# Rebuilding the front of a transformer block with adaptive layer norm: weight quantisation moved behind attention, modulation folded into the weights, GpSimd for the third bf16 part

**Profiler page.** How to read it: one execution, slowest core, us unless ns; L and a number is a source line. 1 busy time by engine, 2 the same in 40 slices (tenths; PEclk the granted TensorE clock), 3 DMA queues, 4 the chain that set the end, 5 groups by cost and what they waited for, 6 DMA issues and landing times. The chain is left out here.

```text
span 1399.9 us, 43842 instructions
## 1 busy us (share of the span) xinstructions
PE 1262.3 (90%) x18822; PEld 750.2 (54%) x18822; DVE 1185.0 (85%) x2228; ACT 753.5 (54%) x1036; POOL 276.7 (20%) x319
## 2 busy tenths in 40 slices
PE   4277847899999999999999999999986999999998
PEld 1144522455556565555565565555533666666665
DVE  3878859899999999999999999999807988888885
ACT  2345620567666677666676666776781333333332
POOL 2411132110200100101101001001103333333332
PEclk8589975899999999999999999999996999999999
DMA  6036592321311310401401301300002111111100
GB/s 167 0 102 201 171 180 41 57 47 23 74 36 23 84 29 19 94 19 30 93 9 42 81 8 46 78 9 11 7 6 53 31 46 34 45 34 45 34 27 19
DMA packets 115188, 75.26 MB, mean 54 GB/s; under 512 B 75336, under 2 KB 108106, under 8 KB 115018
## 3 DMA queue, kind: packets, MB, share of 16 engines
q1 hardware_dynamic: 111306, 69.57, 21.0%
q10 hardware_dynamic: 3712, 3.15, 0.8%
HBM read 47.13 MB, written 25.56 MB: 52 GB/s over the span
## 5 line engine op out<-in xcount | busy, mean ns | idle before, releaser
L881 DVE TENSOR_REDUCE part_max<-banks 128x1 f32<-128x512 f32 (+3 forms) x1120 | 700.4, 671 | 56.3 <-PE banks L825 34.2
L919 ACT ACTIVATE probs<-banks 128x1024 f32<-128x1024 f32 (+3 forms) x640 | 542.0, 896 | 308.4 <-PE banks L838 307.6
L820 PE MATMUL banks<-k_in,q_in 96*32 96x512 bf16 (+3 forms) x5120 | 450.0, 360 | 39.2 <-DVE part_max L881 14.7
L838 PE MATMUL banks<-q_in,k_in 99*32 99x512 bf16 (+3 forms) x5120 | 346.5, 349 | 3.1 <-ACT probs L919 2.2
L795 PE MATMUL banks<-probs,v_in 128*32 128x256 f32 (+2 forms) x4608 | 335.5, 368 | 3.7 <-POOL probs L971 3.1
L820 PEld LDWEIGHTS banks<-k_in,q_in 96*32 96x32 bf16 x5120 | 144.9, 97 | 167.9 <-DVE part_max L881 59.2
L971 POOL TENSOR_SCALAR_AFFINE_SELECT probs<-probs 128x512 f32<-128x512 f32 x128 | 81.2, 634 | 735.9 <-ACT probs L919 735.9
L838 PEld LDWEIGHTS banks<-q_in,k_in 99*32 99x32 bf16 x5120 | 128.4, 97 | 100.2 <-ACT probs L919 14.8
L795 PEld LDWEIGHTS banks<-probs,v_in 128*32 128x32 f32 x4608 | 132.2, 110 | 87.6 <-POOL probs L971 8.5
L825 PE MATMUL banks<-mask_q,identb 128*32 128x128 bf16 x2048 | 110.0, 226 | 0.0
L1336 PE MATMUL banks<-wdT_g,h2T 128*128 128x256 f32 (+1 forms) x384 | 94.8, 389 | 4.3 <-ACT h2T L1268 4.3
(11 more groups left out here) (138 smaller groups left out, 1162.3 us busy)
## 6 DMA issues: line engine op xcount, KB each, us to landing
q_in<-q_parts SPq DMA_DIRECT2D x48, 192.0 KB, 3.8
k_in<-k_parts SPq DMA_DIRECT2D x48, 192.0 KB, 3.7
q_parts<-parts SPq DMA_DIRECT2D x16, 384.0 KB, 2.9
k_parts<-parts SPq DMA_DIRECT2D x16, 384.0 KB, 5.7
v_quads<-vs SPq DMA_DIRECT2D x32, 128.0 KB, 4.0
v_stage<-v_quads SPq DMA_DIRECT2D x8, 512.0 KB, 4.7
y_quads<-ys SPq DMA_DIRECT2D x32, 128.0 KB, 2.1
yt<-y_quads SPq DMA_DIRECT2D x32, 128.0 KB, 2.3
```

The costliest lines, as they stand in the source:

```text
L820: mm = pe.matmul(banks[c:c + STRIP, bank, at:at + keys], q_in[0:KR, first + i, q0 + c:q0 + c + STRIP], k_in[0:KR, first + i, j * GT:j * GT ...
L838: mm = pe.matmul(sT[c:c + STRIP, h, lo:GT], k_in[:, buf * QUAD + h, kt * P + c:kt * P + c + STRIP], q_in[:, buf * QUAD + h, qb * GT + lo:( ...
L881: dve.reduce_max(part_max[:, qb % 2, h0:h0 + nh, t, j:j + 1], banks[:, bank, 0:nh * keys].rearrange("p (h k) -> p h k", h=nh), AX.X).then_ ...
L919: act.activation(probs[:, s % 2, 2 * p:2 * p + 2, lo:GT], sT[:, 2 * p:2 * p + 2, lo:GT], ACT.Exp)\
```

**Old kernel.**

- time, median of 3 runs: 1401.44 us (1400.17 to 1402.02)
- the profiled execution's own time, and its span: 1402.4 us, 1399.9 us
- TensorE matmul busy: 1262.3 us (90%)
- VectorE busy: 1185.0 us (85%)
- ScalarE busy: 753.5 us (54%)
- GpSimd busy: 276.7 us (20%)
- mean DMA rate: 54 GB/s

**Computes.**

```python
mod = (silu(c) @ wmod).reshape(2, 6, 1, 256)            # c: 2 x 256, wmod: 256 x 1536
sa, ca, ga, sb, cb, gb = (mod[:, i] for i in range(6))
ga, gb = ((2 * (g >= 0) - 1) * maximum(abs(g), 0.25) for g in (ga, gb))
h = layernorm(x) * (1 + ca) + sa                        # x: 2 x 2048 x 256
q, k, v = split(h @ w_attn + b_attn, 3)                 # 16 heads of 16
x = x + ga * (causal_attention(q, k, v) @ w_proj + b_proj)
h = layernorm(x) * (1 + cb) + sb
x = x + gb * ffn(h)     # silu(Q(h) Q(w_gate)') * (Q(h) Q(w_up)'), then Q(.) Q(w_down)'; 704 hidden
# Q: blockwise FP4 quantise and dequantise, blocks of 16; w_gate, w_up: 704 x 256, w_down: 256 x 704
```

**Change tried.**

`setup_phase` and `qkv_phase` become one `front_phase`. It loads only the two modulation rows that it needs, computes them as columns, folds 1 + ca into the projection weights and sa into the biases, and is unrolled over its eight units, now all of batch 0 first. ScalarE no longer writes a float32 copy of q and k (`full`); VectorE forms the rest from PSUM, and GpSimd forms the third part. The load of the first group's q and k parts is spread over the last units. The four other modulation rows are computed in the ramp. Quantising the FFN weights goes to the last attention group, on VectorE and GpSimd alone, with two sets of scratch tiles where there were three; the row of the projection bias is made behind it on GpSimd; the transposes of the weights go to the start of the FFN stage.

The core of the diff:

```diff
-        setup_phase(nc, kept, x, w_attn, b_attn, w_proj, b_proj, w_gate, w_up, w_down, c, wmod)
...
-            qkv_phase(nc, kept, x, qs_dram, ks_dram, v_dram)
-            attention_phase(nc, kept, qs_dram, ks_dram, v_dram, y_dram, neg_dram)
+            front_phase(nc, kept, x, w_attn, b_attn, w_proj, b_proj, c, wmod, qs_dram, ks_dram, v_dram)
+            attention_phase(nc, kept, wmod, w_gate, w_up, w_down, qs_dram, ks_dram, v_dram, y_dram, neg_dram)
         ffn_phase(nc, kept, x, y_dram, out)
...
-def quant_magic(act, tiles, n):
-    act.activation(tiles["big"][:, 0:n], tiles["xn"][:, 0:n], ACT.Abs, scale=BELOW)
-    return act.activation(tiles["xk"][:, 0:n], tiles["xn"][:, 0:n], ACT.Copy, scale=TIES_DOWN)
+def quant_magic(dve, chain, tiles, n):
+    chain(dve.tensor_scalar(tiles["xk"][:, 0:n], tiles["xn"][:, 0:n], -BELOW, None, ALU.mult))
+    chain(dve.scalar_tensor_tensor(out=tiles["big"][:, 0:n], in0=tiles["xn"][:, 0:n], scalar=BELOW,
+                                   in1=tiles["xk"][:, 0:n], op0=ALU.mult, op1=ALU.max))
+    chain(dve.tensor_scalar(tiles["xk"][:, 0:n], tiles["xn"][:, 0:n], TIES_DOWN, None, ALU.mult))
...
+                if n == NG:
+                    for w in range(2):
+                        sp.wait_ge(parts_out[w], 16 * M * (NG // 2))
+                    load_pieces(sp, kept, qs_dram, ks_dram, 0, 0, 0, PIECES)
+                if n > NG:
+                    per = len(PIECES) // (N - NG - 1)
+                    first = per * (n - NG - 1)
+                    load_pieces(sp, kept, qs_dram, ks_dram, 0, 0, 1, PIECES[first:first + per])
+            sp.wait_ge(misc_in, 32)
...
+            for n in range(2):
+                root(n)
+            for n in range(N):
+                if n + 2 < N:
+                    root(n + 2)
+                for m in range(M):
+                    pool.wait_ge(second_ok, M * n + m + 1)
+                    pool.tensor_tensor(parts[:, n % 2, m, 2, :], rest[:, m, :], parts[:, n % 2, m, 1, :],
+                                       ALU.subtract).then_inc(third_ok, 1)
...
-                bc = [mod[:, b, k, :].unsqueeze(1).to_broadcast([P, TG, C]) for k in (1, 0)]
-                chain(dve.tensor_tensor(hn[:], hn[:], bc[0], ALU.mult))
-                dve.tensor_tensor(hn[:], hn[:], bc[1], ALU.add).then_inc(h_ok, 1)
...
+            def fold(b):
+                for k in range(CT):
+                    dve.tensor_scalar(wab[:, b, k, 0:C], wa[:, k, 0:C], ca1[:, k, b:b + 1], SCALE, ALU.mult, ALU.mult)
+                    ins = dve.tensor_scalar(wab[:, b, k, C:3 * C], wa[:, k, C:3 * C], ca1[:, k, b:b + 1], None, ALU.mult)
+                ins.then_inc(wab_ok, 1)
...
+            def first_rest(n, m):
+                b, i, u = where(n)
+                dve.wait_ge(first_ok, M * n + m + 1)
+                if m == 0:
+                    need(dve, third_ok, M * n)
+                dve.scalar_tensor_tensor(out=rest[:, m, :], in0=banks[:, 2 + m, :], scalar=bqk[:, m, b:b + 1],
+                                         in1=parts[:, u, m, 0, :], op0=ALU.add, op1=ALU.subtract).then_inc(rest_ok, 1)
+            def take_v(n):
...
+                    normalise(n + 1)
+                if n + 2 < N:
+                    take_moments(n + 2)
                 for what, m in ORDER:
                     if what == "first":
-                        dve.wait_ge(first_ok, M * n + m + 1)
-                        if m == 0:
-                            need(dve, third_ok, M * n)
-                        dve.tensor_tensor(rest[:, m, :], full[:, m, :], parts[:, b, m, 0, :], ALU.subtract)\
-                           .then_inc(rest_ok, 1)
-                    else:
-                        dve.wait_ge(second_ok, M * n + m + 1)
-                        dve.tensor_tensor(parts[:, b, m, 2, :], rest[:, m, :], parts[:, b, m, 1, :],
-                                          ALU.subtract).then_inc(third_ok, 1)
-                need(dve, v_out[b], 16 * TG * i)
-                for j in range(2):
...
+                    pe.wait_ge(wab_ok, b + 1)
                 for m in range(M):
-                    need(pe, first_ok, M * (n - 1) + m + 1)
-                    if m == M - 1 and (not isinstance(n, int) or n < B * NG - 1):
+                    need(pe, rest_ok, M * (n - 1) + m + 1)
+                    if m == M - 1 and n + 1 < N:
                         turn_h(n + 1)
                     for k in range(CT):
-                        mm = pe.matmul(banks[:, 2 + m, :], wa[:, k, m * P:(m + 1) * P], hT[:, b, k, :],
+                        mm = pe.matmul(banks[:, 2 + m, :], wab[:, b, k, m * P:(m + 1) * P], hT[:, u, k, :],
                                        start=(k == 0), stop=(k == CT - 1))
                     mm.then_inc(qk_mm, 1)
...
+MOD_AT = [30, 38, 46, 54]
+PREP_EARLY = 4
...
+            if kind == "ramp":
+                sp.dma_start(wm, wmod[:, 2 * C:6 * C].rearrange("(t p) n -> p t n", p=P)).then_inc(wm_in, 16)
+            if kind == "last":
+                sp.wait_ge(mod_mm, 2 * B)
+                for dst, w in zip(raw_weights(kept), (w_gate.rearrange("(a p) c -> p a c", p=WR),
+                                                      w_up.rearrange("(a p) c -> p a c", p=WR),
+                                                      w_down.rearrange("(m p) i -> p m i", p=P))):
+                    sp.dma_start(dst, w).then_inc(raw_in, 16)
             if kind in ("first", "middle"):
...
+            def mod_row(i):
+                b, k = i // 2, i % 2
+                if i == 0:
+                    pe.wait_ge(wm_in, 16)
+                need(pe, mod_ok, i)
+                for t in range(CT):
+                    mm = pe.matmul(o_ps, sc[:, t, b:b + 1].to_broadcast([P, P]), wm[:, t, k * GT:(k + 1) * GT],
+                                   start=(t == 0), stop=(t == CT - 1))
+                mm.then_inc(mod_mm, 1)
...
+                    prepare(dve, [-1, 0, 1])
+            if kind == "last":
+                prepare(dve, range(2, len(pieces) + 1))
             assert chain.n == own_links(kind)
...
+        def prepare(dve, stages):
+            chain = prep.setdefault("chain", Chain(dve, prep_own))
+            for i in stages:
+                if i < 0:
+                    dve.wait_ge(mod_ok, 2 * B)
+                    ins = dve.tensor_scalar(mod[:, :, 2, :], mod[:, :, 2, :], 1.0, None, ALU.add)
+                    for k in (0, 3):
+                        chain(dve.tensor_scalar(flip[:], mod[:, :, k, :], 0.0, 2.0, ALU.is_ge, ALU.mult))
+                        chain(dve.scalar_tensor_tensor(out=mod[:, :, k, :], in0=mod[:, :, k, :], scalar=-1.0,
+                                                       in1=mod[:, :, k, :], op0=ALU.mult, op1=ALU.max))
+                        chain(dve.tensor_scalar(mod[:, :, k, :], mod[:, :, k, :], 0.25, None, ALU.max))
+                        chain(dve.scalar_tensor_tensor(out=mod[:, :, k, :], in0=flip[:], scalar=1.0, in1=mod[:, :, k, :],
+                                                       op0=ALU.subtract, op1=ALU.mult))
+                        dve.sem_inc(gates_ok, 1)
+                    dve.wait_ge(raw_in, 48)
+                    continue
+                if i < len(pieces):
+                    rows, src = pieces[i]
+                    need(dve, quantised, i - 1)
+                    quant_scale(dve, chain, src, Rows(scratch[i % 2], rows), src.shape[1] // QB).then_inc(scaled, 1)
+                if i >= 1:
+                    rows, src = pieces[i - 1]
+                    dve.wait_ge(normed, i)
+                    tiles = Rows(scratch[(i - 1) % 2], rows)
+                    quant_magic(dve, chain, tiles, src.shape[1])
+                    quant_round(dve, chain, tiles, src.shape[1]).then_inc(rounded, 1)
         def take_o(act, G, qb):
@@ -972,21 +994,48 @@
                                            pattern=[[0, QUAD], [1, P]], channel_multiplier=-1).then_inc(masked, 1)
                     if s == 4 and kind != "last":
                         spread(G + 1, (buf + 1) % BUFS)
...
+                    prepare(range(PREP_EARLY, len(pieces) + 1))
+                    add_row()
...
             spread(0, 0)
-            gate_a = kept["mod"][0:1, :, 2, :]
...
+            def add_row():
+                gate_a = mod[0:1, :, 0, :]
+                row = kept["brow"][:].unsqueeze(1).to_broadcast([1, B, C])
+                chain = Chain(pool, gab_own)
+                pool.wait_ge(gates_ok, 1)
+                chain(pool.tensor_tensor(gab[:], gate_a, row, ALU.mult))
+                chain(pool.tensor_copy(gab_parts[:, 0, :, :], gab[:]))
+                chain(pool.tensor_tensor(gab[:], gab[:], gab_parts[:, 0, :, :], ALU.subtract))
+                chain(pool.tensor_copy(gab_parts[:, 1, :, :], gab[:]))
+                pool.tensor_tensor(gab_parts[:, 2, :, :], gab[:], gab_parts[:, 1, :, :], ALU.subtract)\
...
+            def prepare(stages):
+                for i in stages:
+                    if i < len(pieces):
```

(184 more changed lines are left out.)

358 lines of the change are left out of this document (118 added, 240 removed).

**Effect.** Run time went down by 2.2%.

The changed kernel takes 1370.07 us (median of 4 runs, 1367.85 to 1370.77) beside 1401.22 us for the kernel before (4 runs, 1400.17 to 1402.02): a ratio of 0.9775, 95% interval 0.9759 to 0.9792. It is 31 us faster, where 48 were forecast. The profiled execution took 1370.31 us, its span is 1368.8 us.

What follows compares the result with a forecast made beforehand. Stages were taken to run one after another, each counting in full, with weight quantisation setting the front's first time. The front gains 80 us, 32 are given back: 48 us faster, 1353 us, between 1332 and 1376.

Steps and rivals of the forecast that it cites:

- The start of the front: Before the first q and k matmul: quantisation moved away, first projection at about 27 us instead of 79.5, a gain of 52.
- The units of 512 rows: Eight units of the front: each falls from about 13.5 to near 10 us, a gain of about 28 us.
- Its reason: In the front's units: VectorE loses 5.2 us each; PE and transfers, 2.5 MB a unit, then hold a unit near 10 us.
- The transfers: In the front: if the transfers bind, they take 0 to 15 us off its gain of 80 us.
- The ramp: After the front: starts with its parts loaded, but four modulation rows cost TensorE some us; no net change.
- The end of attention: Last attention group: six pieces at about 9 us each, some 25 us hidden; FFN's start pushed by 26 us.
- The forecast wait for a mask: End of attention: a mask of the last diagonal tiles, needed by the value matmuls, stands some 7 us behind in GpSimd's queue.
- The start of the FFN stage: Ahead of the FFN pipeline: the transposes of the weights cost 6 us more.
- The forecast's worst case: Units stay at 13.5 us, only 52 us gained, 57 us of quantisation and transposes exposed behind attention: 1406 us; slower given 0.03.

**Why the direction was right and the size too large.**

Main cause of the outcome, 1370 us where it was 1401: the front no longer waits for the quantisation of the FFN weights. Its first q and k matmul comes at 24.5 us where it came at 79.5. About 27 us of that are paid again behind attention, where the six pieces in which the weights are quantised now end 15 us after attention's last transposes: with the quantisation left out the changed kernel took 1340.9 us.

- **The start of the front** was forecast to gain 52 us and gained 55.0. The step held. The trace of the kernel before has the six pieces from 19.9 to 62.5 us, 42.6 of the 55; the rest stood behind them one after the other.
- **The units of 512 rows**, eight in the front, were forecast to fall from 13.5 to about 10 us, for 28 us in all. They fell to 11.2, and the stretch by 15.8 us. This is the step that failed, the mis-sized term of the sum. TensorE has 11.2 us of work a unit and was busy for all 90.5 us of the units at a granted clock of 1.00. In one unit of the trace after, stretches of 5.31 and 1.88 us are q and k, 1.04 the transposes and 3.62 v, overlapping a little. The forecast named TensorE as a limit without adding up its rows. Counting the matmuls of the code is not enough: the trace has 128 records of q and k matmuls for the 64 that the eight units issue with float32 inputs, two of about 0.44 us for each. The work could be read in the trace of the kernel before, whose groups for the units have 61.0, 29.1 and 7.5 us: 97.6 in all, 12.2 a unit with the overlaps counted twice.
- **Its reason was wrong too.** It added up the 5.2 us a unit that VectorE loses. What held TensorE in the kernel before was one hand-over, the second of the two modulation passes (shift and scale of the normalised rows), which VectorE ends just ahead of the transposes: 12.6 us of waiting in all. With the two passes alone left out of the kernel before (2.46 us of VectorE's work a unit) it took 1388.9 us beside 1399.4, 2.4 us of this ahead of the first unit; with the four third parts alone moved to GpSimd (2.76 us a unit) 1397.2 beside 1399.7. Both passes lie on the way to the transposes, but only two of the four third parts, 1.4 us, and of these 0.9 were lost again: normalising took 2.24 us beside GpSimd's work, not 1.37. With the third parts back on VectorE the changed kernel took 1371.5 us with TensorE still never idle. So the third part on GpSimd gave some 3 us in the kernel before, and in the changed one no more than the runs can tell.
- **The other part of the 15.8 us**, about 2, stood in no term of the forecast: slower matmuls in the kernel before. Its first twelve q and k records took 7.31 us beside 6.87 after, at a granted clock of 0.74, and behind its last wait (clock 0.84 from 165 to 176 us) four took 3.44 us beside 1.88, and v 3.80 beside 3.62.
- **The transfers** were given 0 to 15 us as a reserve. The stretch between the last matmul of the front and the ramp (the row maxima of the first attention group) grew from 12.0 to 16.1 us, with all DMA engines busy (share 1.07). With 2.3 MB of loads put behind the barrier that stretch fell by 10 us, the ramp then waited 18.2 us for them, and the time stayed at 1368.1 us: they are a limit of this end of the front.
- **The ramp** was put at no net change. It took 1.6 us less. Its wait of 12.2 us for k_in is gone, but all of that except 2.2 us had run beside another: VectorE stands 8.08 us at a cast while GpSimd clears k_in, in both kernels.
- **The end of attention** was forecast to cost 26 us and cost 31.3. A piece of 1024 columns takes 10.9 us, not 9 (all six take 59 us, not 54). VectorE now does in three operations what ScalarE did in two, 2.5 us a piece without the stretching beside GpSimd, and it still waits 2.0 us for GpSimd's write-back of a piece before it scales the next but one. The forecast wait for a mask is there, 10.3 us, but costs nothing: with one stage fewer ahead of the masks it fell to 0.2 us and the kernel took 1371.3 us, since the chain of pieces and the bias row end later than attention.
- **The start of the FFN stage** was forecast to cost 6 us and cost 4.7. The transposes take 6.9 us of TensorE. The folding of the down weights waits for them and then stands ahead of rstd in GpSimd's queue (VectorE waits 4.60 us for it), but VectorE's folding of the projection weights, which before took 8.3 us beside GpSimd's, now takes 1.3.
- **The forecast's worst case**, 1406 us, had units of 13.5 us and 57 us exposed behind attention. The units became shorter, and 36 us came back.

The 17 us between the 48 forecast and the 31 measured are made up so: 12 too few in the units, 4 in the transfers ahead of the ramp, 5 at the end of attention and 1 in the attention groups; 3 more than forecast at the start of the front, 1.6 in the ramp and 1.3 in the FFN stage. The last three made up 6 of the 23 us that were missing; that they did is luck.

Left open: how much more of the 55 us could be kept with the pieces quantised elsewhere, for instance spread over the groups, was not tried. Nor was the float32 copy of q and k that ScalarE no longer writes tried alone, though ScalarE is in the loop that set the units before.

**What to carry to other kernels.**

Before counting what an engine is relieved of, look at what the busiest engine of the loop waits for, and follow that wait back step by step: of two edits that took about the same work from VectorE one was worth 10.5 us and the other 2.5. The list of idle times names the last step of the way; the timeline ahead of it shows which other operations lie on it. Sum the work of every engine a unit, since the next limit (here TensorE's 11.2 us) caps the gain. Work moved out of a serial front is free only up to the time at which the stage it is moved to would have ended; a wait of TensorE inside that stage counts only if nothing else ends later.

**What the hardware showed.**

VectorE's operations with two inputs in SBUF stretched while GpSimd worked. The same scalar_tensor_tensor of 88x1024, in the last group of the changed kernel, beside a GpSimd multiplication and with GpSimd idle:

```profile
956.40 2.83 DVE L182 SCALAR_TENSOR_TENSOR big_w<-xn_w,xk_w 88x1024 f32<-88x1024 f32 x1
...
988.83 1.22 DVE L182 SCALAR_TENSOR_TENSOR big_w<-xn_w,xk_w 88x1024 f32<-88x1024 f32 x1
```

GpSimd's multiplication into `xn_w` ran from 955.90 to 958.15. VectorE's operation, begun at 956.40, ended at 959.23, 1.08 us behind it: about its whole length when alone. A cast of 16 elements a partition took 8.08 us in the ramp and ended with GpSimd's memset of k_in:

```profile
133.03 13.75 POOL L978 MEMSET k_in<- 3x16384 bf16 x1
...
138.73 8.08 DVE L877 CAST neg<-neg 128x16 bf16<-128x16 f32 x1
```

Reductions from PSUM took 0.57 us each beside the same memset (eleven from 132.26 us) and 0.58 behind it (22 from 151.19 us). The Trainium skill, page "SBUF — State Buffer", section "SBUF: two separate sides", says that VectorE and GpSimd share a pair of SBUF ports under an exclusive lock, taken by VectorE's operations in a two-port mode or, against a GpSimd operation that reads SBUF, with two SBUF inputs, and that the loser blocks until the other's whole instruction is over. The trace agrees, with 2.83 us beside 1.22 and the cast that ended with the memset; in which mode the cast ran it does not show.

This stretch is not why a piece takes 10.9 us here and took 8.2 in the kernel before (there the scaling of two pieces began at 33.91 and 42.14 us). There, too, one such operation a piece took 2.83 us beside a GpSimd multiplication:

```profile
29.04 2.83 DVE L159 SCALAR_TENSOR_TENSOR xk<-big,xk 88x1024 f32<-88x1024 f32 x1
```

The difference of 2.7 us is near the time of the three operations with which VectorE took over ScalarE's two steps of a piece: 0.62, 1.22 and 0.69 us when alone, 2.5 together.
